# Second layer's scan: the norm's scaling as one GpSimd operation over two tiles, with the inverse deviation in the array of the squares

**Profiler page.** One profiled execution on the slowest core, in us unless ns is written; L12 is line 12 of the kernel. 1 busy time (PEld: TensorE's weight loads), 2 busy tenths in 40 slices (PEclk: granted clock), 3 DMA queues, 4 the chain that ended last, 5 costly groups with the idle time before them and its releaser, 6 DMA issues. The chain is left out here.

```text
span 3326.0 us, 39365 instructions
## 1 busy us (share of the span) xinstructions
PE 3008.1 (90%) x11488; PEld 1709.3 (51%) x11488; DVE 2650.1 (80%) x3521; ACT 2227.8 (67%) x3409; POOL 2225.6 (67%) x1615
## 2 busy tenths in 40 slices
PE   3589999999999999999989999999978899999987
PEld 1157666666666667777334434443433444444432
DVE  5989989898989898555999999999999444555543
ACT  2457676766777666665566666566664888888886
POOL 3578888888888787777467776776785344444443
PEclk7689999999999999999999999999999999999999
DMA  3034444444444444555222222222321222222222
GB/s 98 13 94 133 125 132 124 122 131 124 129 127 126 128 122 119 144 146 160 67 70 72 72 70 72 69 73 70 89 72 48 96 97 96 103 103 103 103 103 88
DMA packets 199617, 335.38 MB, mean 101 GB/s; under 512 B 21379, under 2 KB 57380, under 8 KB 199020
## 3 DMA queue, kind: packets, MB, share of 16 engines
q1 hardware_dynamic: 199404, 332.86, 32.9%
HBM read 325.69 MB, written 7.09 MB: 100 GB/s over the span
## 5 line engine op out<-in xcount | busy, mean ns | idle before, releaser
L1694 POOL TENSOR_TENSOR c_hc<-c_h,c_c_rep 128x1024 f32<-128x1024 f32 x256 | 603.8, 2359 | 275.1 <-DVE c_h L1736 214.4
L1736 DVE TENSOR_TENSOR_SCAN c_h<-c_decay,c_carry,c_v_ps 128x512 f32<-128x512 f32 x512 | 638.0, 1292 | 1.1 <-issue 1.1
L2207 POOL TENSOR_TENSOR d_acc<-d_acc,d_prod 128x512 f32<-128x512 f32 x240 | 311.3, 1307 | 420.6 <-DVE d_prod L2275 420.4
L1579 ACT ACTIVATE c_decay<-c_dt,c_a_cols 128x512 f32<-128x512 f32 x512 | 363.9, 720 | 340.5 <-DVE c_h L1736 339.1
L2167 ACT ACTIVATE d_hmid<-d_up,n_b 128x1024 f32<-128x1024 f32 x512 | 531.7, 1117 | 83.4 <-PE d_up L2069 83.2
L1397 PE MATMUL c_y_ps<-c_hc,ident 128*128 128x512 f32 x1024 | 495.8, 607 | 45.4 <-POOL c_hc L1694 33.6
L687 POOL TENSOR_TENSOR ab_inner_low<-ab_inner,ab_inner_high 128x512 fp32r<-128x512 f32 x264 | 341.3, 1293 | 243.4 <-ACT ab_inner_high L570 242.1
L559 ACT ACTIVATE ab_gate_ps<-ab_gate_ps,ab_raw_d 128x512 f32<-128x512 f32 x264 | 174.6, 661 | 432.3 <-PE ab_gate_ps L414 432.2
L2275 DVE SCALAR_TENSOR_TENSOR d_prod<-d_ring,n_b,d_w_rep 128x512 f32<-128x512 f32 x240 | 180.1, 751 | 276.2 <-PE d_ring L2079 153.9
L669 POOL TENSOR_TENSOR ab_hc<-ab_h,ab_c_rep 128x512 f32<-128x512 f32 x256 | 331.2, 1294 | 85.0 <-DVE ab_h L740 65.2
L675 POOL TENSOR_TENSOR ab_gu_low<-ab_raw_gu,ab_gu_high 128x512 fp32r<-128x512 f32 x264 | 340.9, 1291 | 4.4 <-ACT ab_gu_high L546 4.4
(11 more groups left out here) (312 smaller groups left out, 6399.2 us busy)
## 6 DMA issues: line engine op xcount, KB each, us to landing
ab_raw_gu<-in_b_experts SPq DMA_DIRECT2D x264, 256.0 KB, 3.4
ab_w_rep<-ab_w_scratch SPq DMA_DIRECT2D x264, 256.0 KB, 3.6
c_c_rep<-c_c_scratch SPq DMA_DIRECT2D x256, 256.0 KB, 3.1
d_w_rep<-d_w_scratch SPq DMA_DIRECT2D x256, 256.0 KB
ab_raw_d<-in_b_experts SPq DMA_DIRECT2D x264, 129.0 KB, 2.1
ab_raw_x<-in_xT SPq DMA_DIRECT2D x32, 256.0 KB, 4.7
out<-xT SPq DMA_DIRECT2D x8, 512.0 KB, 10.2
xT<-in_xT SPq DMA_DIRECT2D x1, 3072.0 KB, 12.4
```

The source lines that it names most:

```text
L1579: nc.scalar.activation(decay[:, i % DEC, :], dt[:, s, m, :], ACT.Exp, scale=a_cols[:, n * NM + m:n * NM + m + 1]).then_inc(decay_ready, 1)
L1694: nc.gpsimd.tensor_tensor(hc[:, q % HC], h[:, q % HR], c_rep[:, q % BC].unsqueeze(1).broadcast_to([P, PAIR, CH]), ALU.mult).then_inc(hc_re ...
L1736: nc.vector.tensor_tensor_scan(out=h[:, q % HR, m, :], data0=decay[:, i % DEC, :], data1=v_ps[m][:], initial=carry[:, i:i + 1], op0=ALU.mu ...
L2207: nc.gpsimd.tensor_tensor(acc[:, s, g, :], acc[:, s, g, :], prod[:, q % PR, :], ALU.add).then_inc(add_ready, 1)
```

**Old kernel.**

| | before |
|---|---|
| time, median of 3 runs | 3328.8 us |
| the profiled execution, its own time | 3327.86 us |
| its span in the profile | 3326.0 us |
| VectorE busy, share of the span | 2650.1 us, 80% |
| TensorE busy | 3008.1 us, 90% |
| ScalarE busy | 2227.8 us, 67% |
| GpSimd busy | 2225.6 us, 67% |
| first and last scaling (line 1768) start at | 1718.5 and 2557.0 us |

**Task.**

```python
def _layernorm(x, axis=-1, eps=1e-05):
    m = jnp.mean(x, axis=axis, keepdims=True)
    v = jnp.var(x, axis=axis, keepdims=True)
    return (x - m) / jnp.sqrt(v + eps)

x = _layernorm(x + _L0_attn_ref(...), axis=-1)
x = _layernorm(x + _L0_ffn_ref(...), axis=-1)
x = _layernorm(x + _L1_attn_ref(...), axis=-1)   # 512 inner features, 16 states each
x = _layernorm(x + _L1_ffn_ref(...), axis=-1)

# of _L1_attn_ref, the recurrence:
h = dA * h + (dt_t * u_t)[:, :, None] * B_t[:, None, :]
y_t = jnp.einsum('bdn,bn->bd', h, C_t)
```

**Change tried.** The two operations of VectorE that scale the two tiles at step 30 become one operation of GpSimd over both, after its step 31. It reads the inverse deviation as a broadcast operand. ScalarE now writes that deviation not into PSUM bank `bank_b` but into the first half of `z`, which holds the squares until the variance is formed. TensorE's waits on `scaled` ahead of its next use of `bank_b` become waits on `rstd_ready`.

```diff
+        rstd = z[:, 0]
...
                     if not is_int(r, 0, 1):
-                        pe.wait_ge(scaled, (r - 1) * 2)
+                        pe.wait_ge(rstd_ready, (r - 1) * 2)
...
                             else:
-                                pe.wait_ge(scaled, c * 2)
+                                pe.wait_ge(rstd_ready, c * 2)
...
                         if last:
-                            pe.wait_ge(scaled, c * 2)
+                            pe.wait_ge(rstd_ready, c * 2)
                         mean(c - 1)
...
                 act.wait_ge(rstd_ready, c * 2 + 3)
-                nc.scalar.activation(bank_b[:], bank_b[:], ACT.Exp, scale=-0.5).then_inc(rstd_ready, 1)
+                act.wait_ge(scaled, c + 1)
+                nc.scalar.activation(rstd, bank_b[:], ACT.Exp, scale=-0.5).then_inc(rstd_ready, 1)
...
+            def scale(c):
+                pool.wait_ge(rstd_ready, c * 2 + 4)
+                pool.wait_ge(zc_ready, c * 2 + 4)
+                nc.gpsimd.tensor_tensor(xT[:, :, bass.ts(c % NCH, CH)], zc[:],
+                                        rstd.unsqueeze(1).broadcast_to([P, 2, CH]), ALU.mult).then_inc(scaled, 1)
...
+                    if q == 31:
+                        scale(c - 1)
...
                 if half == 0:
-                    dve.wait_ge(var_ready, c + 1)
+                    dve.wait_ge(scaled, c + 1)
...
                 if c >= 0:
-                    dve.wait_ge(scaled, (c + 1) * 2)
+                    dve.wait_ge(scaled, c + 1)
...
-            def scale(c):
-                dve.wait_ge(rstd_ready, c * 2 + 4)
-                for half in range(2):
-                    nc.vector.tensor_tensor(xT[:, half, bass.ts(c % NCH, CH)], zc[:, half], bank_b[:], ALU.mult
-                                            ).then_inc(scaled, 1)
...
-                    if q == 30:
-                        scale(c - 1)
```

**Outcome.** Run time stayed within half a per cent, down by 0.24%.

| | before | after |
|---|---|---|
| time, median of 16 runs each | 3330.59 us | 3321.71 us |
| the profiled execution, its own time | 3327.86 us | 3321.73 us |
| its span in the profile | 3326.0 us | 3319.9 us |

The ratio of after to before is 0.9976, with a 95% interval of 0.9968 to 0.9984. On 3330.6 us that is 8.0 us less (5.3 to 10.7). The change made the kernel faster.

What follows compares the result with a forecast made beforehand. The prediction took VectorE alone to set the pace where the change acts. From 3328.8 us it subtracted 10.3 us for the 16 scalings, giving 3318.5 us, allowed TensorE at most a few us, and forecast 3318.8 us, range 3316.0 to 3324.0.

Steps and rivals of the forecast that it cites:

- The size of the saving: In the second layer's scan, taking 16 scalings off VectorE removes their whole busy time, 10.3 us, about 1.29 us a chunk.
- GpSimd's room in the chunks: GpSimd's added operation of 2.35 us a chunk fits its idle time of 1.18 us a step, recovered in about two steps.
- The tail: At the stage's end, GpSimd's 2.80 us idle before the second gating nearly takes up the added 2.35 us.
- The way to slower: GpSimd's operation stops VectorE for its length: 18.8 us added against 10.3 saved, about 3337 us; slower by over 0.2%: 0.05.
- TensorE: In a chunk's early steps, VectorE arriving earlier might meet a late product of TensorE, costing at most a few us.
- The total: The whole kernel takes 3318.8 us, range 3316.0 to 3324.0; faster by over 0.2% has a chance of 0.80.

**Why the prediction came out right, and where two of its terms were off.**

**The main cause.** VectorE alone set the pace of the second layer's scan, and the change took two operations a chunk off it. The step that held them went from 4.73 to 3.54 us and a chunk from 119.44 to 118.23 us, some 9.6 us in eight chunks. At the stage's end 2.0 us were given back, which leaves 7.6 us; 8.0 us (5.3 to 10.7) were measured. That the limiting engine's work is what counts was shown from the other side too: with two more such operations a chunk on VectorE the chunk grew to 120.63 us and the kernel by 4.3 to 11.0 us. The waits that the change moved are not the cause: with them changed and the scaling left on VectorE, the rest of the chunk took 114.72 us, against 114.71 us before.

**The size of the saving.** The prediction took 10.3 us, the busy time of the 16 operations. This term was mis-sized; at 1.2 us a chunk it comes to 9.6 us. On a saturated VectorE a record overlaps the next one, so a busy time counts the overlap too. Start to start, two such operations cost 1.19 us, while their merged record says 1.30. In the kernel with two more of them, one record was 0.68 us and one operation cost 0.60. The Trainium skill's page "Perfetto Trace Analysis", section "Optimizing Scalar/DVE Operations", says that the profiled latency of such an operation holds a part that overlaps the next instruction. By that rule, the traces agree: 0.68 us recorded, 0.60 us cost.

**GpSimd's room in the chunks.** The prediction said that its added 2.35 us fit into its idle time, and that it recovers in about two steps. That held: with the scaling left out altogether a chunk takes 118.25 us, and with it on GpSimd 118.23 us. In the changed kernel's timeline two multiplications follow the scaling without a gap, and ahead of the third GpSimd waits for VectorE again:

```profile
2203.87 4.82 POOL L1702 TENSOR_TENSOR c_hc<-c_h,c_c_rep 128x1024 f32<-128x1024 f32 x2
2211.18 2.37 POOL L1702 TENSOR_TENSOR c_hc<-c_h,c_c_rep 128x1024 f32<-128x1024 f32 x1 [2.49 <-DVE c_h L1746]
```

**The tail.** The prediction said that the 2.80 us for which GpSimd had idled before the last gating take up the added operation. This step failed. GpSimd's own queue did take it up, as its idle time there only fell to 2.07 us. But the added operation put the first gating (GpSimd's product of gate and features) 2.3 us later against VectorE's first operations for the block of experts that follows. The gating then ran beside a product of two SBUF operands on VectorE, which was held until the gating had ended and took 2.71 us in place of 0.69. The time from the last two scans to the store of the routing weights grew from 17.23 to 19.26 us. With the last chunk's scaling moved two steps earlier, and with the scaling left out, the product took 0.69 us and that time was 17.30 and 17.25 us.

**The way to slower.** The prediction named GpSimd holding VectorE up for the length of its operation, and counted against it that the scans kept their mean beside a busy GpSimd. The mechanism is real and the evidence was too general, as each scan had an input in PSUM. In these traces it struck only operations of VectorE with two inputs in SBUF. The scaling on VectorE read the inverse deviation from PSUM and was free of it. With that operand moved to SBUF, and the scaling left on VectorE, the pair took 3.51 us in place of 1.30 and the kernel became 9 to 19 us slower. So the two halves of the change depend on each other: the new place of the deviation alone costs more than the whole change brings. A reciprocal with one SBUF input ran in 0.35 us in the middle of a GpSimd operation, and a reduction with one ran at 0.69 us across the start of it. The hold works in both directions: where VectorE's operation came first, GpSimd's was 0.43 us longer, 2.79 in place of 2.36. The Trainium skill's page "SBUF — State Buffer", section "Who interferes with whom", has this rule: a VectorE instruction with two SBUF inputs contends with a GpSimd instruction that reads SBUF, and the order of issue decides which of them is blocked. By that rule, the traces agree: VectorE's product was held to 2.71 us, and GpSimd's operation to 2.79.

**TensorE.** The prediction allowed it a few us because it was busy all through a chunk's early steps. In the six chunks from the second to the seventh it took nothing: each is 1.20 to 1.24 us shorter. The last chunk, up to its last product, is 1.09 us shorter. The first saved 0.03 us instead of 1.2 in the profiled execution: two of its steps took 4.17 and 4.26 us, while TensorE's granted clock was 0.83 from 1660 to 1670 us, where it had been 1.00 before. Both steps lie ahead of the first scaling of the stage, where the instructions of VectorE and GpSimd are the same in both kernels. More on this clock stands below.

**The total.** The prediction's 3318.8 us stood against a kernel before of 3328.8 us, which took 3330.6 us when run more often. The prediction's own sum was 3318.5 us; with 1.8 us for the kernel before, 0.7 us of saving too much and 2.0 us not seen at the end, it comes to 3323.0 us. Measured were 3321.7 us. The 1.3 us between them stay open; they are less than the half width of the interval, 2.7 us. The range of 3316.0 to 3324.0 us was wide enough to hold the errors, so that the forecast came within 3 us owes something to luck.

**What to carry to other kernels.**

Price an operation on a saturated engine by what it moves the next operation's start, not by its record. When work moves from VectorE to GpSimd, look for every VectorE operation with two SBUF inputs that will then run beside it, also for those that a later GpSimd operation will be pushed against (one took 2.71 us in place of 0.69 here). Keep one operand in PSUM where it is there anyway. Where an engine's added work has a free place a few steps earlier, put it there and not at the end of a stage.

**What the runs showed of the hardware that was not expected.**

**Records of VectorE that stretch without a change of pace.** Through the stage the scan's record ran from 1253 to 1332 ns in the kernel before and from 1253 to 1460 ns after, while the steps stayed at 3.54 us. In both kernels it was back at 1.27 us right behind a wait of VectorE of 0.33 us for TensorE in the last chunk, from 1.33 us before and 1.46 us after the change; what stretches it stays open. The means over the stage, 1292 ns before, 1351 ns after and 1266 ns with the scaling on VectorE from SBUF, say nothing of the speed: the last belongs to the slowest of the three, with chunks of 121.71 us against 119.44 and 118.23. Its line is:

```profile
L1738 DVE TENSOR_TENSOR_SCAN c_h<-c_decay,c_carry,c_v_ps 128x512 f32<-128x512 f32 x512 | 630.1, 1266 | 1.3 <-issue 1.3
```

**A lower granted clock in the first chunk.** The busy times of the stretch from 1640 to 1680 us (length, TensorE, its weight loads, VectorE, ScalarE, GpSimd, the granted clock, DMA share, GB/s) are for the changed kernel:

```profile
1640.00:1680.00 40.00, 35.16 (x80) 15.89 (x79) 38.74 (x46) 23.31 (x41) 26.80 (x12) 0.93 0.25 73
```

For the kernel with the last chunk's scaling moved two steps earlier they are:

```profile
1640.00:1680.00 40.00, 34.86 (x86) 15.87 (x85) 39.91 (x46) 23.40 (x42) 27.85 (x12) 1.00 0.24 73
```

These two kernels are alike up to the last chunk, so the kernel's code doesn't decide whether the drop from 2.4 GHz, with part of the stretch at the lower level, falls in this place. VectorE idled 1.3 us in the stretch, waiting for TensorE. The kernel before had 1.00 there; the kernels with the deviation moved alone, with the scaling left out and with two more operations on VectorE had 0.92 to 0.93. The kernel before wasn't free of the drop, as it came later:

```profile
1720.00:1730.00 10.00, 7.75 (x15) 3.10 (x14) 10.00 (x12) 6.02 (x13) 7.58 (x4) 0.83 0.25 74
```

VectorE was busy all through these 10 us, so there the lower clock held nothing up. The kernel with the last scaling earlier had 0.83 and a VectorE busy for 10.00 us in the same stretch. What decides the place of the drop in an execution stays open, since each kernel was profiled once.
